# A small vision tower on one core: the second attention and the routing interleaved by tile, values passed through memory, routed rows scattered

## What was changed

- The second projection starts at turn 34 (before 28), the second attention at 38 (before 40), the routing at 43 (before 46); the steps stand in another order in the lists, and banks are shared anew so that the three can run side by side.
- The values `v` go from `v1` to a buffer in memory, 2 transfers a tile, and come back into the attention's layout in 4 transfers a tile; before they were copied from `v1` directly in 12.
- The base rows (`h` plus the unselected rows) are stored tile by tile as the routing makes them. In the tail the selected rows are read back by an indirect transfer into `t_b`, added, and written over by an indirect transfer.
- The one-hot matrices are all kept (`oh9` holds T of them) and the first GATHERED = 6 gather matmuls are done in one turn; the transposed one-hots and their copies go.
- The sums of the absolute FFN weights are made by ScalarE in 4 pieces; before by VectorE in 2.

```diff
-AT_CHOICE, AT_ATT0, AT_FFN, AT_QKV, AT_ATT1, AT_ROUTE = 4, 13, 23, 28, 40, 46
+AT_CHOICE, AT_ATT0, AT_FFN, AT_QKV, AT_ATT1, AT_ROUTE = 4, 13, 23, 34, 38, 43
+GATHERED = 6
...
+        v_hbm = nc.dram_tensor("v_hbm", (T * R, D), F32, kind="Internal").ap()
...
+            def v_out(t):
+                sp.wait_ge(s["v6"], t + 1)
+                split(v_hbm[t * R:(t + 1) * R, :], v1[:, t, :], R, s_vst[t % 2])
+
+            v_out(0)
             for t in range(T):
-                sp.wait_ge(s["v6"], t + 1)
+                if t + 1 < T:
+                    v_out(t + 1)
                 if t >= 3:
                     sp.wait_ge(s["pv7"], t - 2)
                 else:
                     sp.wait_ge(s["quant"], 4)
-                for i in range(IM):
-                    for j in range(2):
-                        split(vm7[j * S:(j + 1) * S, t % 3, i * D:(i + 1) * D],
-                              v1[i * S:(i + 1) * S, t, :], S, s_vrep[t % 3])
-
-            sp.wait_ge(s["pv7"], T)
-            matrix(w1raw, w1f, "wlast")
-            matrix(w2raw, w2f, "wlast")
+                sp.wait_ge(s_vst[t % 2], 2 * 16 * (t // 2 + 1))
+                for j in range(2):
+                    split(vm7[j * S:(j + 1) * S, t % 3, :].rearrange("p (i d) -> p i d", i=IM),
+                          v_hbm[t * R:(t + 1) * R, :].rearrange("(i k) d -> k i d", i=IM), S, s_vrep[t % 3])
+
             for t in range(T):
                 n = R if t < T - 1 else R_LAST
-                sp.wait_ge(s["fin"], t + 1)
+                if t == T // 2 + 1:
+                    sp.wait_ge(s["pv7"], T)
+                    matrix(w1raw, w1f, "wlast")
+                    matrix(w2raw, w2f, "wlast")
+                sp.wait_ge(s["base"], t + 1)
                 split(out[t * R:t * R + n, :], h[0:n, t, :], n, s["stored"])
...
+                if i == 0:
+                    pool.wait_ge(s["t_row"], 2)
+                    pool.wait_ge(s["stored"], 2 * 16 * T)
+                    g.indirect_dma_start(t_b, None, out, bass.IndirectOffsetOnAxis(t_idx[:, 0:1], 0)
+                                         ).then_inc(s["t_base"], 16)
+            pool.wait_ge(s["t_y"], 1)
+            g.indirect_dma_start(out, bass.IndirectOffsetOnAxis(t_idx[:, 0:1], 0), t_y, None).then_inc(s["t_scat"], 16)
+            pool.wait_ge(s["t_scat"], 16)
...
-            v.tensor_scalar(t_y, t_y, t_x[:, WEIGHT_AT:POSITION_AT], None, ALU.mult).then_inc(s["t_y"], 1)
-            for t in range(T):
-                dve.wait_ge(s["t_put"], t + 1)
-                v.tensor_tensor(h[:, t, :], ps[0:R, t % 4, 0:D], h[:, t, :], ALU.add).then_inc(s["fin"], 1)
+            dve.wait_ge(s["t_base"], 16)
+            v.scalar_tensor_tensor(t_y, t_y, t_x[:, WEIGHT_AT:POSITION_AT], t_b, ALU.mult, ALU.add).then_inc(s["t_y"], 1)
...
+            def absum(n):
+
+                act.wait_ge(s[("w1raw", "w2raw")[n // 2]], 16)
+                a.activation(hhi[:].rearrange("p f n r -> p (f n r)")[:, 0:F], wide[:, n * F:(n + 1) * F], ACT.Abs,
+                             accum_out=gam[:, 2 * (n % 2) + n // 2:2 * (n % 2) + n // 2 + 1]).then_inc(s["absum"], 1)
...
-                m_.transpose(ps[0:W3, 3, 128:128 + R], oh9[:, t % 2, :], ident[0:R, 0:R]).then_inc(s["oht"], 1)
+            def gathers(n):
+
+                for t in range(GATHERED) if n == 0 else (GATHERED + n - 1,):
+                    gather(t)
...
-            keep_warm(4)
-            pe.wait_ge(s["t_y"], 1)
-            for t in range(T):
-                if t >= 4:
-                    pe.wait_ge(s["fin"], t - 3)
-                if t == 0:
-                    pe.wait_ge(s["base"], T)
-                m_.matmul(ps[0:R, t % 4, 0:D], ohT[:, t, 0:R], t_y, start=True, stop=True).then_inc(s["t_put"], 1)
```

More of the change, by code:

```diff
@@ L120, in shape_constants @@
     w = np.arange(W3)
+    put("iota", np.tile(np.arange(S), (128, 1)))
+    put("imrow", (w // NSEL * S)[:, None])
     for j in range(1, NSEL):
@@ L177, in vit_tower @@
         v1 = sb("v1", [R, T, D])
-        ohT = sb("ohT", [W3, T, RP])
+        t_idx = sb("t_idx", [W3, 1], I32)
         st = sb("st", [R, T, 12])
@@ L250, in vit_tower @@
             qm7 kbA kbB vm7 S7 smx7 ex7 sum7 pn7 pt7 PT7 pv7 oT7 op7 h7
-            rw G9 rank9 acc oht ohte base aug
-            tv sc fin t_ang t_sin t_hn t_T t_hnT t_next t_qkv t_v t_rot  t_sub
-            t_exp t_o t_pj t_g t_y t_put""".split()
+            rw G9 rank9 acc base aug t_row t_base t_scat
+            tv sc t_ang t_sin t_hn t_T t_hnT t_next t_qkv t_v t_rot t_sub
+            t_exp t_o t_pj t_g t_y""".split()
         s = {n: sem(n) for n in names}
         s_pat = [sem(f"pat{i}") for i in range(PATS)]
+        s_vst = [sem(f"vst{i}") for i in range(2)]
         s_vrep = [sem(f"vrep{i}") for i in range(3)]
@@ L259, in vit_tower @@
             3, 2, 3, 2, 1, 2, [3, 2, 2, 3], 2, 5, 2, 3, 8
+        N_READ9 = 5
         ACT_NORMS = (0, 3)
@@ L296, in sweep, with passed @@
                         step(turn - start)
+        def passed(turn, start):
+            return min(T, max(0, turn - start))
         def only(step, n):
@@ L317, in vit_tower @@
         rk9 = cut(arena_a, at, [R, 2, 12 + 4 * S])
-        oh9 = cut(arena_a, at, [R, 2, W3])
+        oh9 = cut(arena_a, at, [R, T, W3])
         at = [0]
@@ L333, in vit_tower @@
         t_y = cut(xTflat, at, [W3, D])
+        t_b = cut(xTflat, at, [W3, D])
         q6flat = q6[:].rearrange("p t c r -> p (t c r)")
@@ L338, in vit_tower @@
         low = cut(q6flat, [0], [128, 2, F])
+        op7_ps = ps[0:R, 5, D:2 * D]
+        G9_ps = ps[0:R, 6, 4 * RP:4 * RP + S]
         block = ctx.enter_context(nc.Block())
@@ L551, in pn7 @@
                 g.tensor_tensor(p3, p3, spread(sm7[:, t % 2, 2, :], 2, [R, H, S]), ALU.mult).then_inc(s["pn7"], 1)
-            sweep((lambda t: add_row(t, B2, 2, "xn1", "hb1"), AT_FFN + 4),
+            sweep((pn7, AT_ATT1 + 3), (rope_sum, AT_QKV + 3), (lambda t: add_row(t, B2, 2, "xn1", "hb1"), AT_FFN + 4),
                   (lambda t: rsqrt(t, "st1", N_ST1, "rs1", N_RS1), 0), (constants, 1, 1), (h0, 3),
                   (lambda t: rsqrt(t, "z", N_Z, "rs2", N_RS2), 2), (ln_scale(0), AT_CHOICE),
[L556 to L560, removed]
+                  (pn0, AT_ATT0 + 4), (low_, 14, 4), (ln_scale(1), AT_FFN), (nb1, 9, 1),
+                  (lambda t: add_row(t, BO, 1, "xn0", "hb0"), AT_ATT0 + 3), (clear, AT_QKV, 1), (kbA, AT_ATT1),
+                  (augment, AT_FFN + 1, 2), (vm7_, AT_ATT1 + 3), (ln_scale(3), AT_ROUTE), (ln_scale(2), AT_QKV - 1),
+                  (lambda t: add_row(t, BP, 1, "xn2", "hb2"), AT_QKV + 3))
             for i in range(2):
@@ L797, in rank9 @@
                 rk = rk9[:, t % 2, :]
-                G = ps[0:R, 3, 64 * (t % 2):64 * (t % 2) + S]
+                G = G9_ps
                 l = link(dve, "rank9", N_RANK9 * t)
@@ L810, in rank9 @@
                                        ALU.add).then_inc(s["base"], 1)
[L812 to L816, removed]
+            h5 = lambda t: residual(t, 1, ps[0:R, 3, 0:D], "w2", "h5")
@@ L817, in _ @@
+            sweep((rope, AT_QKV + 3), (lambda t: norm(t, 1), AT_FFN + 1), (only(h5, 1), AT_FFN + 5),
+                  (only(h5, 0), AT_FFN + 5), (gw_v, 0, 1), (rank9, AT_ROUTE + 2),
+                  (lambda t: residual(t, 0, ps[0:R, 7, 0:D], "op0", "h4"), AT_ATT0 + 7), (kb0, AT_ATT0 + 1), (vm0_, AT_ATT0 + 1),
+                  (n1, 0), (centre, 0, 1), (z, 2),
                   (lambda t: norm_stats(t, 0, "h0", N_H0), AT_CHOICE),
-                  (lambda t: norm_stats(t, 1, "h4", 1), AT_FFN), (lambda t: norm_stats(t, 2, "h5", 1), AT_QKV),
@@ L819, in _ @@
-                  (lambda t: norm_stats(t, 3, "h7", 1), AT_ROUTE), (ohte, AT_ROUTE + 4), (rank, AT_CHOICE + 4),
-                  (rank9, AT_ROUTE + 3), (rw, AT_ROUTE + 1), (vE, AT_CHOICE + 3), (scales, 14, 1), (quantize, 15, 4),
+                  (lambda t: norm_stats(t, 1, "h4", 1), AT_FFN), (rank, AT_CHOICE + 4),
+                  (vE, AT_CHOICE + 3), (scales, 14, 1), (quantize, 15, 4),
                   (lambda t: softmax_top(t, S7_ps, sm7, pr7, "S7", "pt7", "smx7", S), AT_ATT1 + 1),
-                  (lambda t: softmax_sum(t, sm7, pr7, "ex7", "pn7", "sum7", S), AT_ATT1 + 2),
+                  (lambda t: residual(t, 2, op7_ps, "op7", "h7"), AT_ATT1 + 5),
@@ L823, in _ @@
+                  (lambda t: norm_stats(t, 3, "h7", 1), AT_ROUTE), (kbB, AT_ATT1),
+                  (lambda t: softmax_sum(t, sm7, pr7, "ex7", "pn7", "sum7", S), AT_ATT1 + 2), (rw, AT_ROUTE + 1),
+                  (lambda t: norm_stats(t, 2, "h5", 1), AT_QKV - 1), (lambda t: norm(t, 2), AT_QKV),
                   (lambda t: softmax_sum(t, sm0, pr0, "ex0", "pn0", "sum0", KK), AT_ATT0 + 3), (xlo_, AT_FFN + 1),
-                  (rope, AT_QKV + 2), (lambda t: relu_(t, 0, "w1a", "loa"), AT_FFN + 3, T + 1),
+                  (lambda t: relu_(t, 0, "w1a", "loa"), AT_FFN + 3, T + 1),
@@ L850, in _ @@
                                      ALU.add, t_mm[:, 0:1]))
```

(89 more changed lines are left out.)

54 lines of the change are left out of this document (21 added, 33 removed).

## What the kernel has to compute

```python
h = tok(x)                                    # patches, two norms, projection, cls, positions
h = h + sparse_attention(layernorm(h))        # top 11 tokens of each image are keys
h = h + ternary_ffn(layernorm(h))             # weights rounded to -1, 0, 1
xn = layernorm(h)                             # the second projection and attention
q, k, v = split_heads(xn @ Wq + bq), ...      # 16 heads of 16
a = softmax(causal(rope(q) @ rope(k).T / 4))
h = h + (a @ v) @ Wp + bp
xn = layernorm(h)                             # routing: 4 tokens by weight, 3 are processed
weights = xn @ router_w + router_b
topv, topi = top_k(weights, 4)
sel_idx = sort(topi[:, :3])
proc = block(xn[sel_idx]) * weights[sel_idx]  # attention and FFN on the 3 tokens
h = h + zeros.at[sel_idx].set(proc) + xn * (1 - (weights > topv[:, -1]))
```

## Where the time went without the edit

| what | value |
|---|---|
| median of 3 runs | 449.85 us |
| profiled execution, its own time | 449.32 us |
| span in the profile | 447.5 us |
| mean granted TensorE clock | 0.877 |
| TensorE matmul busy | 360.5 us (81%) |
| VectorE busy | 282.3 us (63%) |
| GpSimd busy | 179.6 us (40%) |
| ScalarE busy | 109.3 us (24%) |

### One profiled run, no edit

The page is one execution under the profiler, slowest core; times in us unless marked ns, Lnnn a source line. Parts: engine busy times, 40 slices in busy tenths (PEclk is TensorE's granted clock), DMA queues, the critical chain, the costliest instruction groups (busy, mean ns, idle before and its releaser), DMA issues.

```text
span 447.5 us, 7833 instructions
## 1 busy us (share of the span) xinstructions
PE 360.5 (81%) x2803; PEld 284.3 (64%) x2803; DVE 282.3 (63%) x819; ACT 109.3 (24%) x260; POOL 179.6 (40%) x291
## 2 busy tenths in 40 slices
PE   3989958989999899778777788869788765748892
PEld 2867847978887677556565565447677654526782
DVE  1668995485766866755655444357569997775513
ACT  2134522422333521101111101234142413202010
POOL 1488644374332541241423233659556554100000
PEclk9999985875999999988989878999959887658998
DMA  8649500000000000000100000000111110500004
GB/s 240 182 124 279 188 14 1 1 1 0 1 1 2 1 1 1 2 20 18 26 0 1 1 0 1 0 0 9 29 32 31 32 29 16 184 3 2 0 1 109
DMA packets 16126, 17.76 MB, mean 40 GB/s; under 512 B 4992, under 2 KB 13465, under 8 KB 16088
## 3 DMA queue, kind: packets, MB, share of 16 engines
q1 hardware_dynamic: 16088, 17.26, 13.7%
HBM read 13.52 MB, written 1.21 MB: 33 GB/s over the span
## 4 chain that ended last, share of the span: by engine, by line
PE 47%; DVE 21%; SPq 14%; issue 7%; DMA 5%; POOL 2%; ACT 1%; POOLq 0%; DVEq 0%; ACTq 0%
SPq L346 14%; PE ps L1348 6%; PE ps L1325 5%; DMA arena_a<-in_patches 5%; PE ps L1207 3%; DVE hhi L746 3%; PE ps L1351 3%; PE ps L1221 2%; PE ps L1218 2%; PE ps L1282 2%; DVE hlo L749 2%; PE ps L1071 2%; PE ps L1311 2%; PE ps L1253 2%; PE ps L1236 2%
## 5 line engine op out<-in xcount | busy, mean ns | idle before, releaser
L435 POOL TENSOR_SCALAR rs<-mv 111x1 f32<-111x1 f32 x66 | 17.0, 258 | 135.2 <-DVE mv L581 113.1
L436 POOL TENSOR_TENSOR rs<-rs,mhalf 111x1 f32<-111x1 f32 x66 | 37.5, 568 | 5.5
L1325 PE MATMUL ps<-w2q,hhi 128*111 128x256 f32 x88 | 23.7, 304 | 11.1 <-issue 10.6
L726 DVE TENSOR_TENSOR h<-ps,h 111x256 f32<-111x256 f32 x33 | 13.2, 408 | 27.9 <-PE ps L1282 15.9
L760 DVE TENSOR_TENSOR arena_a<-ps,cst 111x512 f32<-111x512 f32 x11 | 7.6, 692 | 36.6 <-PE ps L1351 36.6
L1117 PE MATMUL ps<-q,arena_a 128*111 128x256 f32 x132 | 30.3, 379 | 0.0
L1348 PE MATMUL ps<-wqkv,arena_a 128*111 128x512 f32 x44 | 29.6, 809 | 0.0
L929 ACT ACTIVATE xa<-h,rs 111x256 f32<-111x256 f32 x22 | 13.1, 598 | 55.5 <-POOL rs L438 55.5
L446 POOL TENSOR_TENSOR wide<-wide,cst 74x768 f32<-74x768 f32 x11 | 17.0, 1546 | 23.0 <-DMA wide<-v 23.0
L746 DVE TENSOR_SCALAR hhi<-ps,b1f 128x224 fp32r<-128x224 f32 (+1 forms) x48 | 18.3, 424 | 10.8 <-PE ps L1311 10.7
L1117 PEld LDWEIGHTS ps<-q,arena_a 128*111 128x111 f32 x132 | 22.3, 176 | 4.4
(11 more groups left out here) (241 smaller groups left out, 952.3 us busy)
## 6 DMA issues: line engine op xcount, KB each, us to landing
arena_a<-in_patches SPq DMA_DIRECT2D x10, 336.0 KB, 8.1
wide<-v SPq DMA_DIRECT2D x66, 32.0 KB
wide<-v SPq DMA_DIRECT2D x66, 5.0 KB
wide<-in_W1T SPq DMA_DIRECT2D x1, 1024.0 KB, 8.7
wide<-in_W2T SPq DMA_DIRECT2D x1, 1024.0 KB, 12.8
wide<-in_w1f SPq DMA_DIRECT2D x1, 1024.0 KB, 5.0
wide<-in_w2f SPq DMA_DIRECT2D x1, 1024.0 KB, 7.4
out<-h SPq DMA_DIRECT2D x10, 96.0 KB
```

What stands on the lines that cost most here:

```text
L435: l(g.tensor_scalar(rs[:, t, 0:1], mv[:, t, 1:2], LN_EPS, None, ALU.add))
L436: l(g.tensor_tensor(rs[:, t, 1:2], rs[:, t, 0:1], mhalf[0:R, :], ALU.pow), shift)
L1325: last = m_.matmul(ps[0:R, 3, 0:D], x[:, f, t % 2, 0:R], w2q[:, f, :], start=(f == 0 and x is hhi), stop=(f == FC - 1 and x is hlo))
```

## Timing with the edit

The kernel now needs 7.8% less time.

The changed kernel takes 413.16 us (median of 10 runs, 410.42 to 418.65) against 449.25 us for the kernel before in the same comparison. By the medians 36 us, or 8%, are gone. Some executions of a kernel fall into a state that is slower by more than 1.5%, and the ratio is taken over the others: 0.9223, with a 95% interval of 0.9173 to 0.9272.

The account below looks back on a forecast made before the run. Neither TensorE nor VectorE alone was taken to limit 188 to 403.5 us; the sync engine's issues lay on the second attention's path. Stage minus 23 and end minus 8 made minus 31 of 449.85, about 419 us, range 405 to 436.

Parts of the forecast that it names:

- Halving the issues takes the sync engine off the path: Second attention: value-copy issues fall from 12 to 6 a tile, about 7.3 to 3.7 us, taking the sync engine off the path.
- The stage falls by 23 us: Joined second projection, attention and routing, 188 to 403.5 us before: from 215.5 to 192 us, minus 23 us.
- 160 us of matmul at 83% busy: Joined stage: some 160 us of matmul remain; 197 us at 81% busy, 178 at 90%, so 192 us was taken.
- a better clock in the routing: Routing: its 18.64 us of TensorE work at a clock of 0.61 would be about 13 us at 0.87.
- the two shares that the forecast weighed: Joined stage, TensorE's busy share: 81%, as its first stretch reached before, giving 197 us, or 90%, giving 178 us.
- The 30.5 us at a low clock fill up: Routing, 373 to 403.5 us, TensorE busy 18.64 us at clock 0.61: side by side with projection and attention, it fills up.
- The end falls by 8 us: End of the kernel, 13.0 us: one addition and one indirect write leave about 4.5 us, minus 8 us.
- The sums on ScalarE are worth about 1 us or nothing: Sums of the absolute FFN weights, moved to ScalarE: a gain of about 1 us or nothing.
- The rival: FFN stalls on VectorE's relu steps, joined stage runs at VectorE's pace: stage grows 18 us, time 460 us; slower given 0.04.

## Afterwards

### Why the prediction was right, and where its terms were off

The forecast was 419 us, 31 us less, and faster with a chance of 0.90. Measured are 413.16 us, 36 us less, inside the range of 405 to 436 us. Between the two traces the difference is 31.1 us, just the forecast's sum, but its terms differ: the stage gave 6.5 us less than forecast, the first layers and the end gave 4.8 and 1.6 us more. That these cancel is luck.

**Main cause.** The second attention no longer waits for the end of the second projection. Both now run side by side, and the sync engine's issues of the value copies fit under that work. The part from the first FFN output matmul to the last gather fell by that from 232.2 to 215.7 us, the largest piece of the gain. Projection and attention scores (first and last start behind the comma), in the kernel before:

```profile
L1348 PE MATMUL ps<-wqkv,arena_a x44: 592/682/1195, 188.1 to 290.9; 128*111 128x512 f32 x44
...
L1376 PE MATMUL ps<-early,arena_b x264: 285/285/585, 293.8 to 356.6; 64*111 64x148 f32 x132
```

In the changed kernel:

```profile
L1378 PE MATMUL ps<-wqkv,arena_a x44: 592/592/1061, 235.7 to 317.0; 128*111 128x512 f32 x44
...
L1408 PE MATMUL ps<-early,arena_b x264: 285/285/586, 251.6 to 344.0; 64*111 64x148 f32 x132
```

The first score started 2.9 us behind the start of the projection's last product; now it starts 65 us ahead of it. The part in three pieces, cut at the attention's first and last output matmul, in all traces but the one with the sums on VectorE:

| us | to the first attention output | attention outputs | to the last gather | sum |
|---|---|---|---|---|
| before | 138.6 | 75.3 | 18.3 | 232.2 |
| before, values through memory | 138.4 | 63.7 | 19.2 | 221.3 |
| changed | 109.3 | 92.3 | 14.1 | 215.7 |
| changed, direct copies | 109.4 | 91.5 | 13.9 | 214.8 |
| changed, projection beside the FFN | 108.6 | 85.6 | 13.9 | 208.1 |
| changed, routing behind the attention | 109.7 | 64.1 | 54.1 | 227.9 |

Some 29 us are won ahead of the attention, 17 us are lost in it, and 4 us are won behind it. Neither the transfers through memory nor the projection's later start is needed for that: the medians of those two kernels are 417.31 and 411.21 us against 413.16 us. In the kernel with the projection beside the FFN, its last product starts at 281.1 us and the scores at 255.7 us, so the two overlap there as well. The overlap with the attention was not undone alone, nor were the shared banks and the lists that go with it, so which of these carries the 29 us is read from the traces and not shown by a run.

The routing is not newly laid under the attention. In the kernel before its gathers already started at 342.2 us, while the attention's outputs went on to 384.2 us. Moved wholly behind the attention it costs 12.2 us in this part and 16 us in the median, so this overlap is needed, but most of it was there before.

The rest of the gain is the end behind the tail's last VectorE step (13.0 to 3.4 us) and the two VectorE reduces that left the chain of the first layers (4.8 us). The end was not undone alone; its cause is read from the traces, where one indirect write stands in place of the one-hot products, additions and stores.

**"Halving the issues takes the sync engine off the path."** The reading of the old trace was right: there the attention ran at 7.5 us a tile, the pace of 12 issues, and the old kernel with only the values through memory took 8.5 us less, fastest against fastest. But in the new order the halving was not needed. A tile takes 9.2 us there, and 12 issues of 7.3 us fit under it; with the routing behind the attention it takes 6.4 us. The sync engine's share of the chain of waits was 14% before and is 1% with either part alone. The six issues took 2.2 us a tile (1.41 us for the four back, 0.79 us for the two out), not the 3.7 us of the forecast. The two gains in the stage do not add: 17.4 us and 10.9 us alone, 16.5 us together.

**"The stage falls by 23 us."** Between the two traces it fell by 16.5 us. The forecast took 160 us of matmul at 83% busy, for 192 us, counted from a later point, 18 us into the FFN. Over the whole part its steps read as follows: TensorE was busy 178.9 us before, 5.6 us less for a better clock in the routing leaves 173, and at 83% that is 208 us. The share was what failed. In the two other traces with routing beside attention and projection (direct copies; sums on VectorE) TensorE was busy 171.1 of 215.3 us and 169.7 of 213.8 us: the work was as expected or less, but the share was 79%. In the changed kernel's own trace it was 81%, the lower of the two shares that the forecast weighed, with 176.1 us of work at a lower clock. The kernel before and the changed one over the whole part, by windows (us, then PE, PEld, DVE, ACT and POOL busy with counts, clock, DMA share, GB/s):

```profile
170.30:403.30 233.00, 178.86 (x1541) 134.18 (x1542) 148.10 (x438) 47.29 (x119) 96.51 (x133) 0.85 0.07 21
```

```profile
165.50:382.00 216.50, 176.11 (x1531) 135.77 (x1532) 152.49 (x428) 46.55 (x119) 98.87 (x132) 0.85 0.11 33
```

The forecast took 5 us off for a better clock in the routing and set nothing against it. In these two traces the mean clock is 0.85; in the two others it is 0.87 and 0.88. What the end of the routing won (0.61 to 0.67) the FFN in part gave back: without the projection beside it, it ran at 0.80 to 0.85 in four traces. With the projection beside it from turn 30, the stretch up to the FFN's end (169.2 to 251 us) was granted 0.98, and 0.87 in the kernel before (170.3 to 279 us).

**"The 30.5 us at a low clock fill up."** They did so in small part. In the last 30.3 us up to the end of the gathers TensorE was busy 18.44 us at a clock of 0.61 before and 23.10 us at 0.67 now. Behind the attention's last output, where the routing stands alone, 14.1 us are left of 18.3.

**"The end falls by 8 us."** 9.6 us. The mechanism was as told; addition and indirect write took 3.9 us (412.53 to 416.4), not 4.5; the trace before has no indirect transfer, and its issue took 1.01 us here.

**"The sums on ScalarE are worth about 1 us or nothing."** This step failed. The forecast gave no row for it, and both reduces of 2.20 us stood in the chain of waits of the kernel before. With the sums on VectorE again the kernel took 422.14 us, its fastest run 6.9 us over the changed kernel's fastest.

**The rival** was that the FFN would stall on VectorE's relu steps and the joined stage would run at VectorE's pace, for 460 us. It came in part. In the FFN TensorE was busy 50.02 of 67.9 us. Of its 18 idle us the trace puts 9.9 on VectorE's steps, but only 1.2 of them on the relu's, and 8.0 on nothing that it shows. VectorE was busy 48.98 of 57 us in the middle of the joined stage, and its share of the chain of waits rose from 21% to 27%. The idle time that was removed was larger: in the whole part TensorE's fell from 54 to 40 us.

### What to carry to other kernels

When two parts of a change remove the same wait, test each alone on both sides: the sum of single gains (28 us here) can be far above what both give (16.5 us). A stage that leaves TensorE idle and its clock low, like the routing moved wholly behind the attention, with 18.71 of 54.5 us busy at 0.56, is better off here under a dense one, even though that one is slower for it (9.2 and not 6.4 us a tile). But look first at what already overlaps: a run that separates two layers more than the kernel before did shows more than the change won. Before a small operation is written off by its engine's busy share, look for it in the chain of waits; two reduces of 2.20 us were worth at least about their whole length.

### What was not expected of the hardware

Some VectorE operations grew when they were laid beside GpSimd's. In the timeline of the changed kernel (start, us, engine, line, operation), an addition of the routing runs under GpSimd's masking of the values:

```profile
310.94 1.56 POOL L467 TENSOR_TENSOR wide<-wide,cst 74x768 f32<-74x768 f32 x1
...
311.15 1.63 DVE L824 SCALAR_TENSOR_TENSOR h<-xa,arena_a,h 111x256 f32<-111x256 f32 x1
```

It takes 1.63 us, and ends 0.28 us behind GpSimd's operation. With the routing behind the attention, where GpSimd has little to do, none of the 11 takes longer than 0.486 us. Three groups of the routing by busy time and mean, in the changed kernel:

```profile
L824 DVE SCALAR_TENSOR_TENSOR h<-xa,arena_a,h 111x256 f32<-111x256 f32 x11 | 8.8, 798 | 0.4
L810 DVE TENSOR_SCALAR arena_a<-cst,xa 111x37 f32<-111x37 f32 x11 | 6.3, 569 | 0.4
L622 DVE CUSTOM_DVE_ANT_0 arena_a<-arena_a 111x37 f32<-111x37 f32 x11 | 4.5, 406 | 0.4
```

The same three with the routing behind the attention:

```profile
L824 DVE SCALAR_TENSOR_TENSOR h<-xa,arena_a,h 111x256 f32<-111x256 f32 x11 | 5.3, 485 | 0.4
...
L810 DVE TENSOR_SCALAR arena_a<-cst,xa 111x37 f32<-111x37 f32 x11 | 2.7, 245 | 0.4
L622 DVE CUSTOM_DVE_ANT_0 arena_a<-arena_a 111x37 f32<-111x37 f32 x11 | 2.2, 197 | 0.4
```

That is 19.6 against 10.2 us for the same work. Not all of it is new: in the kernel before, where the routing ran partly beside the attention, the three took 14.9 us (6.5 us of it the second group). And which of them grows hangs on what meets what: with the projection beside the FFN the addition took 0.486 us at most, the other two grew more, and the sum was 19.2 us. The Trainium skill, "SBUF — State Buffer", section "SBUF: two separate sides", says that VectorE and GpSimd share one pair of ports as an exclusive lock: for a VectorE operation with two SBUF inputs beside a GpSimd one that reads SBUF, the first holds it for its whole instruction and the other waits. The addition that ends just behind GpSimd's operation agrees that it waited, though the 0.28 us behind are less than the 0.485 us that it takes alone. What these 9 us (5 us over the kernel before) cost the joined stage was not tried alone; the forecast did not have them.
